# Layer 2's preface: lengths from per-row sums, groups of three tiles through five steps, one vector for columns and rows

**Profiler page.** How to read it: one execution, slowest core, us unless ns; L and a number is a source line. 1 busy time by engine, 2 the same in 40 slices (tenths; PEclk the granted TensorE clock), 3 DMA queues, 4 the chain that set the end, 5 groups by cost and what they waited for, 6 DMA issues and landing times.

```text
span 1589.2 us, 24120 instructions
## 1 busy us (share of the span) xinstructions
PE 1297.4 (82%) x9319; PEld 935.6 (59%) x9319; DVE 1227.0 (77%) x2066; ACT 988.6 (62%) x1542; POOL 145.4 (9%) x91
## 2 busy tenths in 40 slices
PE   6999999999987998517887879699999998007797
PEld 5777777777765444513222222399998887006686
DVE  5787777777772224894888888789899999988994
ACT  6888888888862223453999999855555554532003
POOL 1000000000000000021444444200000000000000
PEclk9999999999996999656789898699999999558899
DMA  6455555554530000102334335666767774100001
GB/s 171 152 164 164 162 161 165 157 168 154 166 116 4 1 1 1 53 1 80 119 126 137 128 133 183 212 201 203 211 212 220 225 226 142 52 6 1 1 1 54
DMA packets 149173, 192.13 MB, mean 121 GB/s; under 512 B 8604, under 2 KB 120132, under 8 KB 148548
## 3 DMA queue, kind: packets, MB, share of 16 engines
q1 hardware_dynamic: 148868, 190.05, 37.8%
q0 software_dynamic: 192, 0.54, 0.1%
HBM read 146.76 MB, written 43.81 MB: 120 GB/s over the span
## 4 chain that ended last, share of the span: by engine, by line
PE 52%; DVE 20%; issue 10%; ACT 9%; POOL 7%; SPq 1%; DMA 0%; DVEq 0%; POOLq 0%; ACTq 0%
PE PS L621 13%; PE PS L594 9%; PE PS L776 8%; POOL arena L513 7%; PE PS L791 6%; PE PS L647 5%; ACT arena L1048 4%; DVE arena L1628 4%; PE PS L756 3%; DVE arena L1165 2%; DVE scal L1146 2%; DVE arena L1146 2%; PE PS L578 2%; PE PS L659 1%; DVE arena L1313 1%
## 5 line engine op out<-in xcount | busy, mean ns | idle before, releaser
L776 PE MATMUL PS<-T,arena 128*128 128x129 f32 x2048 | 259.0, 280 | 25.1 <-DVE arena L1636 25.1
L621 PE MATMUL PS<-A,arena 128*128 128x129 f32 x2048 | 261.9, 281 | 5.2 <-DVE arena L1313 5.1
L776 PEld LDWEIGHTS PS<-T,arena 128*128 128x128 f32 x2048 | 239.8, 192 | 38.3 <-DVE arena L1636 34.7
L1048 ACT ACTIVATE arena<-arena,scal 128x512 f32<-128x512 f32 x256 | 170.7, 715 | 142.2 <-DVE arena L1628 142.1
L621 PEld LDWEIGHTS PS<-A,arena 128*128 128x128 f32 x2048 | 240.3, 193 | 7.7 <-DVE arena L1313 6.0
L737 PE MATMUL PS<-T 128*128 128x512 f32 (+1 forms) x288 | 188.7, 743 | 46.6 <-DVE arena L1582 44.0
L1313 DVE TENSOR_TENSOR arena<-arena,adjT 128x1024 f32<-128x1024 f32 x128 | 156.7, 1225 | 83.0 <-ACT arena L921 82.6
L594 PE MATMUL PS<-T 128*128 128x512 f16 x768 | 187.4, 380 | 0.0
L1303 DVE SCALAR_TENSOR_TENSOR arena<-arena,PS 128x1024 f32<-128x1024 f32 x128 | 156.2, 1221 | 21.3 <-PE PS L594 8.4
L914 ACT ACTIVATE arena<-arena,scal 128x512 f32<-128x512 f32 x256 | 169.2, 710 | 0.0
L921 ACT ACTIVATE arena<-arena,par 128x1024 f32<-128x1024 f32 x128 | 159.0, 1242 | 0.3 <-DVE arena L1303 0.3
(11 more groups left out here) (183 smaller groups left out, 1616.7 us busy)
## 6 DMA issues: line engine op xcount, KB each, us to landing
arena<-in_adj_dram SPq DMA_DIRECT2D x128, 512.0 KB, 3.7
A<-factor SPq DMA_DIRECT2D x128, 512.0 KB, 4.3
factor<-arena SPq DMA_DIRECT2D x136, 256.0 KB, 2.5
arena<-row_scalar SPq DMA_DIRECT2D x14, 256.0 KB, 4.4
A<-in_x_dram SPq DMA_DIRECT2D x4, 512.0 KB, 6.1
x_spill<-A SPq DMA_DIRECT2D x1, 2048.0 KB, 6.3
h_spill<-A SPq DMA_DIRECT2D x1, 2048.0 KB, 6.3
T<-h_spill SPq DMA_DIRECT2D x4, 512.0 KB, 5.0
```

The source lines that it names most:

```text
L621: last = nc.tensor.matmul(out_group(c, k), ring[n % NR][:, at:at + P], X1[:, J, :], start=(J == 0 and k in (0, KT - 1)), stop=(J == NT - 1 ...
L776: last = nc.tensor.matmul(out2(c)[:, k // 2, k % 2, :], wbuf[n % NW][:, at:at + P], Trow1[:, J, :], start=(J == 0 and k % 2 == 0), stop=(J ...
L1048: nc.scalar.activation(sig[n % NSIG][:, jj * CH:(jj + 1) * CH], srow[c % 2], ACT.Sigmoid, bias=S("sc_j")[:, J:J + 1]).then_inc(s["sig_read ...
```

**Starting point.**

| | before |
|---|---|
| median of 3 runs | 1586.94 us (1579.95 to 1589.41) |
| the profiled execution, time / span | 1591.07 / 1589.2 us |
| busy: PE / VectorE / ScalarE / GpSimd | 82% / 77% / 62% / 9% of the span |
| VectorE on one 128x32 vector | 0.19 to 0.25 us, reciprocal 0.36 us |
| ScalarE copy PSUM to SBUF, 128x512 | 0.585 us |
| ScalarE table load | 1.28 us |
| VectorE dots of the input's length, 32 tiles | 6.9 us |
| VectorE pass over 128x4096 | 4.44 us |
| GpSimd product of 128x4096 (h_spill's source) | 11.26 us |
| DMA issue to landing, median: 256 KB factor store / 2 MB h_spill | 2.5 / 6.3 us |

**Task.**

```python
x = proj(x)
h = proj(mobius_matvec(W, x))
h = proj(mobius_add(h, proj(expmap0(b[None, :]))))
h_t = logmap0(h)
local_t = logmap(h[:, None, :], h[None, :, :])      # all pairs of rows
scores = h_t @ att_wl
scores = scores[:, None] + (h_t @ att_wr)[None, :] + att_b[0]
adj_att = jax.nn.sigmoid(scores) * adj
support_t = jnp.einsum('ij,ijd->id', adj_att, local_t)
h = proj(expmap(support_t, h))
h = jax.nn.relu(logmap0(h))
return proj(expmap0(h))
# then: x = _layernorm(x + that)
```

**Change tried.**

- The layer norm's rstd and the lengths use a reciprocal root as exp(-0.5 ln x) on ScalarE with one correction step on VectorE; the input's length comes from the variance and rstd rather than from a dot over the row.
- Normalise, transpose, copy, project (with three more columns for xb, xl, xr) and copy back run in groups of three tiles; the dots of the projected rows (mm) follow group by group.
- The length of h after the bias addition comes from mm, xb and the bias's own length, so h is not made first. The rows are made once, as TMP = alpha R + beta b, and this array serves both the columns T and the spill h_spill (before, GpSimd made another one for the spill).
- augS and augM (now 16 rows each) are made from one array Z with eight transposes and go through DRAM into place.
- The last columns, and the scores, are worked out behind the first turns of the factor stage.

```diff
-            serve(lambda: sp.dma_start(x_d, A[:, :, :].rearrange("p t f -> p (t f)")))
-            sp.wait_ge(s["hr_ready"], 1)
-            sp.dma_start(h_d, A[:, :, :].rearrange("p t f -> p (t f)")).then_inc(s["hr_stored"], 16)
-            serve(lambda: sp.dma_start(row_d, srow_sb[0:NT, :]))
-            sp.wait_ge(s["dma_answered"], 16 * asked[0])
-            sp.wait_ge(s["hr_stored"], 16)
+            sp.wait_ge(s["norm_dve"], NG)
+            sp.wait_ge(s["norm_act"], NGA)
+            sp.dma_start(x_d, A[:, :, :].rearrange("p t f -> p (t f)")).then_inc(s["x_stored"], 16)
+            sp.wait_ge(s["aug_copied"], 1)
+            sp.dma_start(aug_d.rearrange("(b q) n -> b (q n)", q=4).rearrange("b (q p) -> q b p", p=P),
+                         augT.rearrange("q (b p) -> q b p", p=P)).then_inc(s["aug_stored"], 16)
+            sp.wait_ge(s["aug_stored"], 16)
+            sp.wait_ge(s["x_stored"], 16)
+            sp.dma_start(augS[0:AUG, :], aug_d[0:AUG, :]).then_inc(s["aug_loaded"], 16)
+            sp.dma_start(augM[0:AUG, :], aug_d[AUG:2 * AUG, :]).then_inc(s["aug_loaded"], 16)
+            for q in range(4):
+                rows = slice(NT // 4 * q, NT // 4 * (q + 1))
+                sp.wait_ge(s["bulk_ready"], 2 * (q + 1))
+                sp.dma_start(h_d.rearrange("p (t f) -> p t f", f=D)[:, rows, :], TMP[:, rows, :])\
+                    .then_inc(s[f"h_kept{q}"], 16)
...
-            pool.wait_ge(s["hr_asked"], 1)
-            pool.wait_ge(s["dma_answered"], 16)
-            pool.tensor_tensor(A[:, :, :], R, S("hr").unsqueeze(2).to_broadcast([P, NT, D]), ALU.mult)\
-                .then_inc(s["hr_ready"], 1)
+            pool.wait_ge(s["norm_dve"], 1)
+            step(10, pool.memset(Z[:, :, :, 6:8, :], 0.0))
+            step(11, pool.memset(Z[:, 0, :, 6, :], 1.0))
+            pool.memset(Z[:, 1, :, 6, :], -0.125).then_inc(s["z_cleared"], 1)
...
+                else:
+                    pool.wait_ge(s[f"h_kept{n}"], 16)
...
-            to_columns(lambda t: A[:, t, :])
-            project(WT)
-            pe.wait_ge(s["proj_copied"], 1)
-            for t in range(NT):
-                last = nc.tensor.matmul(PS[:, 0, 3 * t:3 * t + 3], tile_T(t), wv, start=True, stop=True)
-            last.then_inc(s["extra_ready"], 1)
-            ask_wait()
-            pe.wait_ge(s["proj_copied"], 2)
-            to_columns(lambda t: TMP[:, t, :])
-            ask_wait()
-            pe.wait_ge(s["columns_copied"], columns[0])
-            nc.tensor.transpose(PS[0:NT, 7, 0:P], S("sc_i"), ident[:, :]).then_inc(s["pe_answered"], 1)
-            ask_wait()
-            pe.wait_ge(s["row_copied"], 2)
-            for aug in range(2):
-                for t in range(NT):
-                    last = nc.tensor.transpose(aug_ps(aug)[:, t * P:(t + 1) * P],
-                                               augrows[aug][:, t, :], identb[:, :])
-                last.then_inc(s["pe_answered"], 1)
-            pe.wait_ge(s["aug_copied"], 2)
...
+            def x_columns(g):
+                pe.wait_ge(s["norm_dve"], g + 1)
+                pe.wait_ge(s["norm_act"], min(g + 1, NGA))
+                if g >= 2:
+                    pe.wait_ge(s["xcol_copied"], g - 1)
+                for i, t in enumerate(group(g)):
+                    last = nc.tensor.transpose(PS[:, g % 2, i * P:(i + 1) * P], A[:, t, :], ident[:, :])
+                last.then_inc(s["xcols_ready"], 1)
+            def x_project(g):
+                pe.wait_ge(s["xcol_copied"], g + 1)
+                if g >= 6:
+                    pe.wait_ge(s["extra_copied"], g - 5)
+                for i, t in enumerate(group(g)):
+                    last = nc.tensor.matmul(projected(g)[:, i, :], tile_T(t), WTv, start=True, stop=True)
+                last.then_inc(s["rows_projected"], 1)
...
+            def h_columns(g):
+                pe.wait_ge(s["bulk_ready"], g + 1)
+                if g >= 4:
+                    pe.wait_ge(s["bulk_copied"], g - 3)
+                for k in range(KT):
+                    last = nc.tensor.transpose(PS[:, 4 + g % 4, k * P:(k + 1) * P], TMP[:, g * KT + k, :],
+                                               ident[:, :])
+                last.then_inc(s["bulk_columns"], 1)
+            h_columns(0)
+            pe.wait_ge(s["z_ready"], 1)
+            for b in range(8):
+                last = nc.tensor.transpose(PS[:, 0, :].bitcast(BF16)[:, b * P:(b + 1) * P],
+                                           Zall[:, b * P:(b + 1) * P], identb[:, :])
+            last.then_inc(s["augT_ready"], 1)
+            for g in range(1, 6):
+                h_columns(g)
+            pe.wait_ge(s["aug_copied"], 1)
+            pe.wait_ge(s["aug_loaded"], 32)
             for n, (c, g) in enumerate(factor_turns):
+                if n < 7:
+                    pe.wait_ge(s["bulk_copied"], (1, 1, 2, 2, 2, 2, NCH)[n])
                 if n >= 2:
...
+                if n < 2:
+                    h_columns(6 + n)
+                if n == 8:
+                    pe.wait_ge(s["scores_ready"], 1)
+                    pe.wait_ge(s["factor_ready"], 4)
+                    nc.tensor.transpose(PS[0:NT, 7, 0:P], S("sc_i"), ident[:, :]).then_inc(s["scores_row"], 1)
...
+            def rsqrt(name):
+                asked[0] += 1
+                act.wait_ge(s["act_asked"], asked[0])
+                steps.link(nc.scalar.activation(S("y0"), S(name), ACT.Ln))
+                nc.scalar.activation(S("y0"), S("y0"), ACT.Exp, scale=-0.5).then_inc(s["act_answered"], 1)
...
-            sqrt("var")
-            normalise(R1)
-            columns_copy()
-            sqrt("ss")
...
+            rsqrt("ss")
+            def x_normalise(g):
+                t = group(g)[2]
+                nc.scalar.activation(A[:, t, :], R1[:, t, :], ACT.Identity, scale=col("rstd", t),
+                                     bias=col("shift", t)).then_inc(s["norm_act"], 1)
+            def x_copy(g):
+                act.wait_ge(s["xcols_ready"], g + 1)
+                n = len(group(g)) * P
+                nc.scalar.copy(T[:, group(g)[0] * P:group(g)[0] * P + n], PS[:, g % 2, 0:n])\
+                    .then_inc(s["xcol_copied"], 1)
+            def r0_copy(g):
+                act.wait_ge(s["rows_projected"], g + 1)
+                nc.scalar.copy(R[:, group(g)[0]:group(g)[-1] + 1, :], projected(g)[:, :, 0:D])\
+                    .then_inc(s["r0_copied"], 1)
+            act.wait_ge(s["rstd_ready"], 1)
+            for i in range(NG + 3):
+                if i < NGA:
+                    x_normalise(i)
+                if i == 3:
+                    rsqrt("ss")
+                if i == 7:
+                    fn(S("y1"), S("y0"), ACT.Ln, bias=1.0)
+                    fn(S("y2"), S("y0"), ACT.Ln, scale=-1.0, bias=1.0)
+                if 1 <= i <= NG:
+                    x_copy(i - 1)
+                if i >= 3:
+                    r0_copy(i - 3)
+            rsqrt("ss")
...
+            fn(S("y0"), S("y1"), ACT.Tanh)
+            nc.scalar.preload_act_table_set("natural_log_exp_and_others")
+            rsqrt("ss")
+            def h_copy(g):
+                act.wait_ge(s["bulk_columns"], g + 1)
+                nc.scalar.copy(T[:, g * CH:(g + 1) * CH], PS[:, 4 + g % 4, :]).then_inc(s["bulk_copied"], 1)
+            def h_scale(g):
+                for k in range(KT):
+                    t = g * KT + k
+                    last = nc.scalar.activation(TMP[:, t, :], R[:, t, :], ACT.Copy, scale=col("alpha", t))
+                last.then_inc(s["act_scaled"], 1)
+            act.wait_ge(s["alpha_ready"], 1)
+            h_scale(4)
+            h_copy(0)
+            h_scale(5)
+            act.wait_ge(s["augT_ready"], 1)
+            nc.scalar.copy(augT, PS[:, 0, :].bitcast(BF16)).then_inc(s["aug_copied"], 1)
+            h_copy(1)
+            h_scale(6)
+            h_copy(2)
+            h_scale(7)
+            for g in range(3, NCH):
+                h_copy(g)
             fn(S("y1"), S("y0"), ACT.Ln, bias=1.0)
             fn(S("y2"), S("y0"), ACT.Ln, scale=-1.0, bias=1.0)
-            for h in range(2):
-                act.wait_ge(s["proj_ready"], h + 1)
-                nc.scalar.copy(R[:, 16 * h:16 * (h + 1), :], PSrow[:, 16 * h:16 * (h + 1), :])\
-                    .then_inc(s["proj_copied"], 1)
-            sqrt("ss")
-            fn(S("y0"), S("y1"), ACT.Tanh)
-            scaled(R, R, "c1")
-            trailing_squares("ss", R, range(NT - DQ))
-            sqrt("ss")
-            fn(S("y1"), S("y0"), ACT.Ln, bias=1.0)
-            fn(S("y2"), S("y0"), ACT.Ln, scale=-1.0, bias=1.0)
...
                     ln_square(n + 1)
                 ln_sum(n)
+                if n == 6:
+                    act.wait_ge(s["scores_row"], 1)
+                    nc.scalar.copy(srow_sb[0:NT, :], PS[0:NT, 7, 0:P]).then_inc(s["scores_row"], 1)
+                    act.wait_ge(s["scores_row"], 2)
...
                 ts(dst, S("y0"), 0.5, ALU.mult)
```

(263 more changed lines are left out.)

84 lines of the change are left out of this document (14 added, 70 removed).

**After the run.** Change in run time: -3.0%.

| | before | after |
|---|---|---|
| median (lowest to highest), 4 runs each | 1584.24 us (1579.95 to 1589.41) | 1538.47 us (1534.69 to 1539.77) |
| ratio, 95% interval | | 0.970 (0.9671 to 0.9728) |
| profiled execution, time / span | 1591.07 / 1589.2 us | 1539.77 / 1537.7 us |
| busy PE / VectorE / ScalarE / GpSimd | 82 / 77 / 62 / 9% | 83 / 78 / 63 / 9% |

The kernel before has one run more here than ahead of the prediction, which moved its median from 1586.94 to 1584.24 us.

The account below looks back on a forecast made before the run. The prediction took a serial 95 us stretch, led by VectorE, to bound the kernel where the change acts. With 57 us left, 38 are saved; less about 3 given back, net 35 us, giving 1551 us, range 1540 to 1567.

Parts of the forecast that it names:

- the sum of what stands afterwards: Preface from first moment op to first distance matmul: the work left after the change takes 57 us against 95, saving 38.
- moments and rstd: Start of the preface, the layer norm's moments and reciprocal root: 4 us, as before.
- groups: Preface: eleven groups, ScalarE about 1.4 us each, with filling and a sagging clock, take about 22 us.
- small vectors: Preface behind the groups: the small vectors up to alpha take 13 us.
- first rows and split: Preface after alpha: first rows and split take 6 us.
- transposes and copy: Preface after first rows and split: transposes and copy take 4 us.
- the trip through DRAM: End of the preface: a new trip through DRAM in small pieces takes 8 us.
- What was given back: Inside the factor stage: columns finished behind the first guards, scores and transposes cost about 3 us.
- The slower end: Hand-offs at 1.2 GHz and slow DRAM trip eat the 38; scores, late h stores stall factor stage: 1605 us.
- What was counted as removed: Old preface: dots, full passes, a small op's wait, scaling, squarings, artanh, scores and row copies leave the path, above 40 us.
- The input's dots: Old preface: the dots for the input's length leave the path, 6.9 us.
- The small op of 6.8 us: Old preface: a small op took 6.8 us while GpSimd worked on its 11 us product; this leaves the path.

**Why the prediction was wrong in size and right in kind.**

**What happened.** The kernel went from 1584.24 to 1538.47 us, ratio 0.970, because the serial preface of layer 2, from the layer norm's first moment op to the first distance matmul, fell from 95.0 to 43.3 us. The forecast was 1551 us, range 1540 to 1567; the time lies 1.5 us below the range. Direction and mechanism held: the preface is one chain, and the factor stage behind it is held by ScalarE (97% busy before, 98% after) and keeps its pace, so that what the chain loses is gone from the total, less what the start of that stage gives back.

**The step that failed: the sum of what stands afterwards.** It was put at 57 us and measured 43.3. Each term was too large: moments and rstd 4 against 3.2; groups 22 against 16.9; small vectors 13 against 10.5; first rows and split 6 against 4.0; transposes and copy 4 against 2.1; the trip through DRAM 8 against 6.6. The largest miss is the groups, the eleven groups of three tiles that are normalised, transposed, copied, projected and copied back. The prediction let ScalarE set the pace, at 1.4 us a group from the copy of 512 columns at 0.59 us, which is 15.4 us, and put 6.6 us on top for filling and a slow clock. In the changed kernel the chain runs through TensorE from the first transpose at 641.46 us to the last at 654.79, 13.3 us, and filling and emptying the pipeline take 3.6. The chain near its end, and the windows (PE, PEld, VectorE, ScalarE, GpSimd busy, granted clock, DMA share, GB/s), in which TensorE is full and ScalarE nearly so:

```profile
653.41 0.40 PE PS L762 x3
653.82 0.74 PE PS L771 x6
```

```profile
641.00:646.00 5.00, 4.54 (x20) 4.18 (x21) 4.78 (x21) 3.30 (x10) 0.74 (x3) 0.50 0.00 0
646.00:655.00 9.00, 8.96 (x72) 8.44 (x72) 8.44 (x66) 8.27 (x24) 0.00 (x0) 0.95 0.14 58
```

ScalarE itself was also quicker than 1.4 us a group, since it starts its ops closer together than they last:

```profile
651.90 0.52 ACT L1082 COPY T<-PS 128x384 f32<-128x384 f32 x1
652.26 0.54 ACT L1088 COPY arena<-PS 128x384 f32<-128x384 f32 x1
652.63 0.56 ACT L1075 ACTIVATE A<-arena,scal 128x128 f32<-128x128 f32 x1
653.03 0.54 ACT L1082 COPY T<-PS 128x384 f32<-128x384 f32 x1
```

From one copy of columns to the next are 1.13 us here, though the three ops "last" 1.62. And the clock did not sag, it rose: the first six transposes took 1.51 us and the first group's six projection matmuls 1.61, at 0.50 granted; from 647.8 us on three transposes took 0.33 and six matmuls 0.67 us, a group in 1.0 us, and from 649.8 us on mostly 0.40 and 0.74, with 0.95 granted over 646 to 655 us.

For the smaller terms the prediction gave no working, so why each came out low stays open. What the trace shows is that a reciprocal root needs no table load between logarithm and exponential: ScalarE's pair took 0.24 and 0.23 us. By the Trainium skill, ScalarE: Activation LUTs, section "Table sets: the hidden batching unit", logarithm and exponential share a set; the trace agrees, with no load between the two. One load still stands in the chain of the changed kernel, ahead of the tanh, as one of the kernel before's loads (1.28 us at 688.98 us) stood in its chain:

```profile
658.65 1.28 ACT L1105
```

**What was given back was also mis-sized, the other way.** It was put at 3 us for columns, scores and transposes inside the factor stage. From the first distance matmul to the start of the last product the changed kernel took 286.8 us; the kernel before with one array for columns and spill, whose factor stage is the same as before, took 280.0. (In the profile of the kernel before itself that part took 287.1, on which below.) The changed one starts later (first product 15.1 us after the first distance matmul, against 11.0): VectorE makes the last rows of h between its first two guards, 2.8 us from 684.9 us on. With all rows made ahead, the first product came after 13.1 us and the part took 284.9 us, both 2 us less. And it stops for the scores:

```profile
706.09 1.04 POOL L560 TENSOR_TENSOR arena<-arena 128x512 f32<-128x512 f32 x1 [2.24 <-DVE arena L1767]
706.13 1.27 DVE L1279 TENSOR_TENSOR scal<-scal 128x32 f32<-128x32 f32 x2
...
712.03 1.01 ACT L1157 ACTIVATE PS<-PS 128x1024 f32<-128x1024 f32 x1 [2.60 <-DVE PS L1775]
...
713.20 1.89 POOL L560 TENSOR_TENSOR arena<-arena 128x1024 f32<-128x1024 f32 x1 [6.07 <-DVE arena L1767]
```

The scores take VectorE 3.7 us from 705.9 us on, the next guard comes late, GpSimd stands 6.1 us and ScalarE, the engine that holds the stage, 2.6 us. That the scores cost these 2.6 us of the total is read from the waits; no run leaves them out. So 51.6 saved less 6.8 given back is 44.8, beside 45.8 measured by the medians. The forecast's 38 saved less 3 was 13.6 too low in the first term and 3.8 too low in the second, so a part of the miss cancelled. The slower end that the prediction described did not come: the hand-offs at the low clock ended after 5 us (641 to 646), the trip of the small rows through DRAM took 6.6 us, and GpSimd's first square followed the first guard (at 685.08 us, the guard ended at 685.00), not a store of h.

**Why the profiled spans differ by 51.5.** The profiled execution of the kernel before took 287.1 us from the first distance matmul to the last product, 7.1 more than the 280.0 of its near twin, the kernel with one array for columns and spill. Its TensorE had 0.50 of the clock (1.2 GHz) for the first turns, the twin 1.00 (2.4 GHz), though both had just done the same 64 small transposes and waited 2.4 us. Windows of the kernel before and of the twin, each over the first 14 us of distances:

```profile
732.00:746.00 14.00, 13.57 (x19) 4.05 (x20) 2.65 (x4) 4.39 (x5) 2.93 (x2) 0.50 0.00 0
```

```profile
727.00:741.00 14.00, 12.73 (x30) 3.88 (x30) 7.32 (x8) 8.20 (x10) 4.78 (x3) 1.00 0.01 2
```

TensorE did 19 matmuls in the first and 30 in the second. This slow start was in the execution that was profiled, which was also 6.8 us above its kernel's median. That it is what spreads the runs of the kernel before is likely: that execution's mean granted clock was 0.895, the six of its twenty later runs that took 1586.8 us or more had 0.895 to 0.897, and the fourteen that took 1577.9 to 1584.6 us had 0.900 to 0.908. It was not shown, since only profiled executions tell their clock by stretch.

**Which parts made the 51.6.** Put back alone in the changed kernel, the length of h from its rows lengthened the preface by 12.4 us, the overlap of the groups taken back by 10.0, all rows of h ahead of the small rows by 9.5, and the input's length by dots by 7.1. All four together made it 30.9 us longer, with the total at 1566.96 us, ratio 0.9899. So neither "less work on the rows" nor "overlap" alone is the cause: the four are of like size, and 30.9 of the 51.6 us are shown to be theirs together. The remaining 20.7 us were not undone one by one: the reciprocal roots, the scores put off and the new path of the small rows have no run of their own. The trace of before has for them the scaling of all rows by f, an artanh round trip and the squares x2, 13.3 us from 690.3 to 703.6 (two 128x4096 passes of 4.44 us are in this and the next part), and the whole-array product, scores, 64 transposes and copies behind it.

**What was counted as removed.** The prediction also listed what leaves the path, above 40 us in sum. Two entries did not bear the price given to them, which did no harm to the forecast, since its sum was 95 less what stands afterwards. The input's dots, 6.9 us, cost nothing visible in a preface by steps: in the kernel with all four parts undone, the dots of the projected rows were done 28.88 us after the first moment op, and in the one with the overlap alone undone, which has no dots of the input, after 29.95. In the grouped preface, where VectorE was busy 13.2 of 14 us, they cost 7.1 us: the cheap formula is needed by the pipeline, not by the old order. The small op of 6.8 us was real, and it was a wait: it ended at 714.99 us, as GpSimd's product (703.69 to 714.95) did, and with that product gone it took 0.19 us. But only 3.3 us came through, because a copy of columns by ScalarE ended just behind. By the Trainium skill, SBUF — State Buffer, section "Who interferes with whom", a VectorE instruction with two inputs in SBUF contends with a GpSimd instruction that reads SBUF; the trace agrees, by that 6.79 us op and by the two scores ops that took 1.27 us together beside GpSimd's 1.04 us square in the changed kernel (two such ops took 0.42 us at 708.17). VectorE's product of 128x4096, which started 0.06 us ahead of GpSimd's, was not slowed: 4.43 us, and 4.42 with GpSimd's gone.

**What to carry to other kernels.**

Price a pipeline by the start-to-start time of its ops in the trace, not by the durations printed: overlapped ops here "last" 1.62 us and follow at 1.13. Do it for every engine of the pipeline: here the chain ran through TensorE, and the pace had been taken from ScalarE. When a serial stretch is rebuilt, cost what stands afterwards term by term, and expect parts not to add: the same 6.9 us of dots were free in one order and cost 7.1 us in the other. Work put off into a stage behind is free only if it doesn't hold the engine that bounds that stage at its start.

**What the runs showed of the hardware that was not expected.**

- A 128x32 op of VectorE took 6.79 us instead of 0.2 beside a GpSimd product of 128x4096, and ended 0.04 us after it.
- In two near-equal kernels TensorE began the same factor stage at a granted clock of 0.50 in one profiled execution and of 1.00 in the other, and the first 14 us held 19 and 30 matmuls; the stage took 7.1 us longer in the first, as much as one of the parts of the change.
- In the grouped preface TensorE was granted 0.50 from 641 to 646 us and 0.95 from 646 to 655; six transposes went from 1.51 to 0.66 us. With all transposes behind a wait for all tiles it began 12.5 us after its last work, and the first 24 transposes took 6.1 us at 0.50.
